# A block of attention and a sign-weight FFN on one core: three places in the hand-written order are moved, and one rounding goes from ScalarE to VectorE

## The chip, the cores and the metric

The kernel runs on one core of a Trainium2 chip. The metric is the device time in microseconds (us) of one execution. TensorE (PE) does the matrix products, ScalarE (ACT) the exponentials and most copies out of PSUM, VectorE (DVE) the row maxima and the layer norms' statistics, GpSimd (POOL) masks and subtractions, and SyncE (SP) issues most transfers. Each engine works through its own list of instructions in order and waits on semaphores; nothing reorders them at run time.

## The reference

For 16 batches of 512 tokens of width 128, in float32:

```python
x = layernorm(x + attention(x))        # 16 heads of 8, causal, three heads with a weighted region
x = layernorm(x + ffn(x))
# attention
qkv = x @ c_attn_w + c_attn_b
scores = q @ k.T / sqrt(8), causal; attn = softmax(scores)
attn = attn * mult / sum(attn * mult)  # heads 0 to 2
out = (attn @ v) @ c_proj_w + c_proj_b
# ffn: the weights are +1 or -1
h = relu(s0 * [x, -x] @ w0) * 2        # 256 -> 512
h = relu(s1 * h @ w1) * 2              # 512 -> 512
h = s2 * h @ w2                        # 512 -> 128
```

## The kernel before

The program is a pipeline over batches, written out by hand. One **iteration** n has 4 groups of 10 **steps**, written (g, t). At each step PE computes one set of scores of batch n (`scores`, into the two halves of `score_ps`), and ACT turns it into exponentials (`exp`). PE also computes the scores once more, untransposed, of the batch ahead (`max_scores`, into a ring of three banks of `max_ps`), only for their row maxima, which DVE takes (`take_max`, L681). The maxima of eight heads (a half) are split in three bf16 parts by POOL (`split_rowmax`), transposed by PE (`rowmax_transposes`, L911), copied to `rowmaxT` by DVE (`take_rowmaxT`, L703), and sent by a DMA that ACT issues (`rowmax_rows`, L577) into the rows of `stack` that `scores` reads. Half 1 of batch n is needed at step (2, 0) of iteration n, half 0 of batch n+1 at (0, 0) of iteration n+1. The products of exponentials and values (`sums`, L901) go on at steps 1, 3, 5 and 7.

All other matrix work shares two banks, `bank_ps`. The table `PLACES` names each use of a bank, the batch it belongs to relative to n, the step at which PE fills it and the step at which an engine takes it out. The uses alternate between the banks in the order of the table: `claim` makes PE wait until the use before last is taken out. Uses of a batch that does not exist are left out, and then the parities shift. The uses that matter here: `xT` (transposes of the input), `ffn1_0` to `ffn1_3` (eight matmuls each, L928 and L929, taken by ACT as `h_hi` and `full`), `rowmax1` and `rowmax0` (the transposed maxima), `tok_0` and `tok_1` (attention output turned to tokens, L825, divided by DVE, L730 and L732), `attnT` (its transpose back, taken by ACT), `proj` (the output projection, L986, taken by DVE, L784), `x1T` (the transpose of the first layer norm's result, made by POOL at L472), `ffn0_0` to `ffn0_3`. `NEGMAX_ROWS` has the steps at which ACT issues the two DMAs of maxima, `SPLIT_STEPS` those at which DVE computes a low part; apart from `x1T` DVE does so only for the last batch, POOL for the others.

The FFN's inputs are split in a high part, rounded to float32r, and the exact rest: ACT reads the bank twice, once rounded (L569) and once whole into `full` (through `take`, L548), and DVE or POOL subtracts (`low_part`, L754; `low_part_by_pool`, L444). SP issues nine DMAs `stack<-parts` of 128 KB at (2, 0), x_res and the store once half 0's maxima are out of their bank, and nine DMAs more after (3, 9).

Of the kernel before, what the change touches and what calls it, by code (L numbers as in the profile page):

```python
# [44 lines left out]

PLACES = (
    ("xT", 2, (0, 0), (0, 0)),
    ("ffn1_2", -2, (0, 1), (0, 2)),
    ("ffn1_3", -2, (0, 2), (0, 3)),
    ("q", 2, (0, 3), (0, 4)),  # L50
    ("k", 2, (0, 4), (0, 5)),
    ("ffn2T", -2, (0, 5), (0, 7)),
    ("v", 1, (0, 7), (0, 8)),
    ("ffn2", -2, (0, 9), (0, 9)),
    ("rowmax1", 0, (1, 0), (1, 1)),
    ("tok_0", -1, (1, 1), (1, 1)),
    ("tok_1", -1, (1, 2), (1, 2)),
    ("attnT", -1, (1, 4), (1, 4)),
    ("proj", -1, (1, 6), (1, 7)),
    ("x1T", -1, (2, 5), (2, 5)),  # L60
    ("ffn0_0", -1, (2, 8), (2, 8)),
# [9 lines left out]
FFN2_STEPS = ((0, 5), (0, 5), (0, 6), (0, 6))  # L71

SPLIT_STEPS = {"x1T": (2, 6), "ffn0_0": (2, 9), "ffn0_1": (3, 0), "ffn0_2": (3, 2), "ffn0_3": (3, 3),
              "ffn1_0": (3, 7), "ffn1_1": (3, 9), "ffn1_2": (0, 3), "ffn1_3": (0, 4)}

MIDDLE_STEP = (1, 0)

NEGMAX_ROWS = ((3, 5), (1, 2))

LN_STATS = ((1, 8), (2, 1))  # L80
LN_VAR = ((1, 9), (2, 2))
# [28 lines left out]
def block_kernel(nc, x, w_qkv, b_qkv, w_proj, b_proj, k0, k1, k2, s0, s1, s2, out):  # L110
# [18 lines left out]
    def live(b):  # L129
        return 0 <= b.c < B  # L130

    used_before = {FIRST: 0}
    for n in range(FIRST, LAST + 1):
        used_before[n + 1] = used_before[n] + sum(0 <= n + d < B for _, d in BANK_USES)

    def use(n, what):

        before = [d for w, d in BANK_USES[:[w for w, _ in BANK_USES].index(what)]]
        i = used_before[n.c] + sum(0 <= n.c + d < B for d in before)
        return i % 2, i // 2 + 1  # L140

    def use_of(b, what):

        return use(b + -dict(BANK_USES)[what], what)

    with ExitStack() as ctx:
        def sb(name, shape, dt=F32):
            return ctx.enter_context(nc.sbuf_tensor(name, shape, dt))

        def sem(name):  # L150
            return ctx.enter_context(nc.semaphore(name))
# [5 lines left out]
        bank_ps = ctx.enter_context(nc.psum_tensor("bank_ps", [P, 2, S], F32))  # L157
# [36 lines left out]
        attnT = sb("attnT", [P, S])  # L194
# [7 lines left out]
        full = sb("full", [P, 2, S])  # L202
        x1_hi = sb("x1_hi", [P, S], F32R)
        x1_lo = sb("x1_lo", [P, S], F32R)
        h_hi = [sb(f"h{i}_hi", [P, FT, S], F32R) for i in range(2)]
# [35 lines left out]
        recip_ready = sem("recip_ready")  # L241
        ln_step = [sem(f"ln{i + 1}_step") for i in range(2)]
        rstd_ready = [sem(f"rstd{i + 1}_ready") for i in range(2)]
        split_ready = sem("split_ready")
        stored = sem("stored")

# [10 lines left out]
        def wait_full(eng, u):  # L257
            eng.wait_ge(bank_full[u[0]], u[1])

        def wait_free(eng, u):  # L260
            eng.wait_ge(bank_free[u[0]], u[1])
# [16 lines left out]
        def last_batch(b):  # L278

            return b.c == B - 1  # L280


        def full_slot(b, k):
            return (b.c * 9 + k) % 2
# [256 lines left out]
        def _(act):  # L541
# [4 lines left out]
            def take(u, out_ap, func, **kw):  # L546
                wait_full(act, u)
                nc.scalar.activation(out_ap, bank_ps[:, u[0], :], func, **kw).then_inc(bank_free[u[0]], 1)  # L548

            def exp(n, g, t):  # L550
                act.wait_ge(scored, n.times(G * STEPS, STEPS * g + t + 1))
                if n.c == 0 and g == 0 and t == 0:
                    act.wait_ge(setup_step, 9)
                if t == 0 and not (n.c * G + g < 2):
                    act.wait_ge(summed, n.times(G, g - 1))
                nc.scalar.activation(e[g % 2][:, t, :], score_ps[:, t % 2, :], ACT.Exp,  # L556
                                     scale=SCALE).then_inc(exped, 1)
# [5 lines left out]
                nc.scalar.activation(avT[:, pair, :], av_ps[:], ACT.Copy).then_inc(av_out, 1)  # L563

            def activation_out(b, k, what, func, **kw):
                hi = x1_hi[:] if what == "x1T" else h_hi[int(what[3])][:, int(what[5]), :]
                u = use_of(b, what)
                wait_full(act, u)
                nc.scalar.activation(hi, bank_ps[:, u[0], :], func, **kw)  # L569
                if b.c * 9 + k >= 2:  # L570
                    act.wait_ge(split_ready, b.times(9, k - 1))
                take(use_of(b, what), full[:, full_slot(b, k), :], func, **kw)

            def rowmax_rows(b, half):

                wait_free(act, use_of(b, f"rowmax{half}"))
                nc.scalar.dma_start(stack[b.parity][MAX_ROW:ALL_ROWS, HALF * half:HALF * half + HALF, 0, :],  # L577
                                    rowmaxT[:]).then_inc(rowmax_in[half], 16)

            def iteration(n):  # L580
                for g in range(G):
                    for t in range(STEPS):
                        if live(n):
                            exp(n, g, t)
                        if (g, t) == NEGMAX_ROWS[0] and live(n + 1):
                            rowmax_rows(n + 1, 0)
                        if (g, t) == NEGMAX_ROWS[1] and live(n):
                            rowmax_rows(n, 1)
# [43 lines left out]
        def _(dve):  # L632
# [110 lines left out]
            def layernorm_var(b, i):  # L743
                dve.wait_ge(ln_step[i], b.times(4, 1))
                for t in range(T):
# [4 lines left out]
                nc.vector.tensor_scalar(var_eps[:, i, :].unsqueeze(2), moments[:, :, 1:2], EPS, None,  # L750
                                        ALU.add).then_inc(ln_step[i], 1)

            def low_part(b, k, hi, lo):
                nc.vector.tensor_tensor(lo, full[:, full_slot(b, k), :], hi.bitcast(F32),  # L754
                                        ALU.subtract).then_inc(split_ready, 1)

            def iteration(n):
                for g in range(G):
                    for t in range(STEPS):
                        for b, quarter, step in max_steps(n, g, t):  # L760
                            take_max(b, quarter, step)
                        for what, d, _, step in PLACES:
                            b = n + d
                            if step != (g, t) or not live(b):
                                continue
                            if what[:6] == "rowmax":
                                take_rowmaxT(b, int(what[6]))
                            if what == "v":
                                take_v(b)
                            if what[:3] == "tok":  # L770
                                normalise(b, int(what[4]))
                            if what == "ffn2":
                                u = use_of(b, what)
                                wait_full(dve, u)
                                if b.c > 0:
                                    dve.wait_ge(stored, b.times(16))
                                nc.vector.tensor_tensor(
                                    res2[:].rearrange("p t d -> p (t d)"), bank_ps[:, u[0], :],
                                    res1[:].rearrange("p t d -> p (t d)"), ALU.add).then_inc(bank_free[u[0]], 1)
                            if what == "proj":  # L780
                                u = use_of(b, what)
                                wait_full(dve, u)
                                dve.wait_ge(xres_biased, b.times(1, 1))
                                nc.vector.tensor_tensor(res1[:].rearrange("p t d -> p (t d)"), bank_ps[:, u[0], :],  # L784
                                                        x_res[:].rearrange("p t d -> p (t d)"),
                                                        ALU.add).then_inc(bank_free[u[0]], 1)
                        for what, step in SPLIT_STEPS.items():
                            b = n + dict(BANK_USES)[what]
                            if step != (g, t) or not live(b):
                                continue  # L790
                            if what == "x1T":
                                wait_free(dve, use_of(b, what))
                                low_part(b, 0, x1_hi[:], x1_lo[:])
                            elif last_batch(b):
                                layer, m = int(what[3]), int(what[5])
                                wait_free(dve, use_of(b, what))
                                low_part(b, 1 + FT * layer + m, h_hi[layer][:, m, :], h_lo[layer][:, m, :])
                        if (g, t) == LN_STATS[0] and live(n + -1):
                            layernorm_stats(n + -1, 0, res1)
                        if (g, t) == LN_STATS[1] and live(n + -2):  # L800
                            layernorm_stats(n + -2, 1, res2)
                        if (g, t) == LN_VAR[0] and live(n + -1):
                            layernorm_var(n + -1, 0)
                        if (g, t) == LN_VAR[1] and live(n + -2):
                            layernorm_var(n + -2, 1)

            run(iteration)


# [229 lines left out]
```

## Time and profile before

| | |
|---|---|
| runs | 941.05, 943.38, 946.07 us, median 943.38 us |
| profiled execution | 946.07 us, of which the span of instructions is 944.3 us |
| busy share of the span | PE 89%, DVE 66%, ACT 64%, POOL 55% |
| mean granted TensorE clock | 0.944; full in slices 9 to 38 of 40 |
| DMA | 53.16 MB, mean 56 GB/s |

A row of the timeline has the start and the duration in us, the engine, the line of the code, the operation, what it writes and reads, how many instructions were merged in it, and in brackets how long the engine idled before it and for whom. An instruction can start before the duration of the one ahead of it is over, so paces are read from start to start. The profiled execution is the longest of the three.

### The profile page before, as it was taken

How to read it: one execution, taken by the hardware profiler on the slowest of the kernel's cores; microseconds unless marked ns; L12 is line 12 of the kernel's file. 1: busy time of each engine (PE TensorE's matmuls, PEld its weight loads, DVE VectorE, ACT ScalarE, POOL GpSimd, SP SyncE). 2: the span in 40 equal slices, each digit the busy share in tenths (PEclk: the TensorE clock that was granted, in tenths of full speed). 3: DMA queues.
4: the chain of work that ended last, by engine and by line, in shares of the span. 5: the costliest groups of instructions: out<-in, count | busy, mean ns of one | idle time of the engine just before them, and what ended most of it. 6: DMA issues, size and time to landing. Idle time of an engine off the chain costs nothing.

```text
span 944.3 us, 17048 instructions
## 1 busy us (share of the span) xinstructions
PE 837.2 (89%) x5696; PEld 428.1 (45%) x5696; DVE 619.5 (66%) x2606; ACT 607.8 (64%) x1090; POOL 523.4 (55%) x760
## 2 busy tenths in 40 slices
PE   3257869999999999999999999999999999999855
PEld 1113324545555454545455454545454554544434
DVE  3274848595867768585958677685859586874032
ACT  3104647676777767777777767686776767686823
POOL 1102426575675757575756758575757667484741
PEclk9556979999999999999999999999999999999967
DMA  3655443536354654636363645546363636300000
GB/s 77 66 66 78 53 74 42 69 44 82 42 76 50 75 64 54 76 48 78 46 81 44 76 50 74 63 52 78 46 81 45 76 39 76 40 24 14 12 11 11
DMA packets 66284, 53.16 MB, mean 56 GB/s; under 512 B 4534, under 2 KB 64150, under 8 KB 66198
## 3 DMA queue, kind: packets, MB, share of 16 engines
q1 hardware_dynamic: 65334, 51.30, 43.5%
q8 instruction: 45, 0.74, 0.4%
q10 hardware_dynamic: 864, 0.79, 0.3%
q14 instruction: 41, 0.34, 0.2%
HBM read 9.24 MB, written 4.19 MB: 14 GB/s over the span
## 4 chain that ended last, share of the span: by engine, by line
PE 49%; DVE 12%; ACT 12%; DMA 11%; issue 7%; POOL 6%; SPq 2%; ACTq 0%; POOLq 0%; DVEq 0%
PE av_ps L901 9%; DMA stack<-rowmaxT 8%; PE max_ps L842 8%; PE score_ps L866 7%; PE bank_ps L928 6%; DVE max_ps L681 5%; PE bank_ps L929 5%; ACT e L556 5%; PE bank_ps L825 4%; PE bank_ps L974 3%; POOL res L472 3%; ACT full L548 3%; ACT h_hi L569 3%; DMA stack<-parts 2%; POOL rstd L464 2%
## 5 line engine op out<-in xcount | busy, mean ns | idle before, releaser
L681 DVE CUSTOM_DVE_ANT_0 max_ps<-max_ps,future 128x512 f32<-128x512 f32 (+3 forms) x1024 | 477.8, 517 | 245.4 <-PE max_ps L842 243.1
L556 ACT ACTIVATE e<-score_ps 128x512 f32<-128x512 f32 x640 | 371.0, 613 | 271.0 <-PE score_ps L866 268.9
L842 PE MATMUL max_ps<-stack 72*128 72x512 bf16 (+3 forms) x1024 | 247.7, 312 | 25.6 <-DMA stack<-parts 19.1
L866 PE MATMUL score_ps<-stack 75*128 75x512 bf16 (+3 forms) x1024 | 243.9, 302 | 28.9 <-DMA stack<-rowmaxT 20.9
L436 POOL TENSOR_SCALAR_AFFINE_SELECT e<-e 128x512 f32<-128x512 f32 x256 | 160.1, 637 | 175.7 <-ACT e L556 175.5
L444 POOL TENSOR_TENSOR h_lo<-full,h_hi 128x512 fp32r<-128x512 f32 x120 | 152.8, 1278 | 90.8 <-ACT full L548 90.8
L901 PE MATMUL av_ps<-e,vaug 128*25 128x512 f32 (+3 forms) x2048 | 189.9, 443 | 0.0
L842 PEld LDWEIGHTS max_ps<-stack 72*128 72x128 bf16 x1024 | 81.2, 99 | 160.0 <-issue 81.0
L681 DVE DVE_READ_ACCUMULATOR2_ANT rowmax<- 128x1 f32 x1024 | 143.5, 140 | 0.0
L866 PEld LDWEIGHTS score_ps<-stack 75*128 75x128 bf16 x1024 | 90.9, 98 | 107.7 <-ACT e L556 36.7
L928 PE MATMUL bank_ps<-h_hi,w 128*128 128x512 f32 x256 | 109.3, 427 | 0.2 <-ACT full L548 0.2
L929 PE MATMUL bank_ps<-h_lo,w 128*128 128x512 f32 x256 | 102.6, 401 | 0.0
L569 ACT ACTIVATE h_hi<-bank_ps,scales 128x512 fp32r<-128x512 f32 x128 | 90.8, 709 | 9.6 <-PE bank_ps L929 9.6
L548 ACT ACTIVATE full<-bank_ps,scales 128x512 f32<-128x512 f32 x128 | 91.6, 716 | 0.0
L901 PEld LDWEIGHTS av_ps<-e,vaug 128*25 128x25 f32 x2048 | 37.4, 102 | 68.3 <-issue 63.7
L472 POOL TENSOR_SCALAR res<-res,rstd,shift 128x128 f32<-128x128 f32 x128 | 63.1, 506 | 3.3
L419 POOL TENSOR_TENSOR qk<-qk,parts 128x1024 f32<-128x1024 f32 x15 | 32.1, 2139 | 56.1 <-ACT qk L548 56.1
L928 PEld LDWEIGHTS bank_ps<-h_hi,w 128*128 128x128 f32 x256 | 49.2, 192 | 25.3 <-issue 7.6
L464 POOL TENSOR_TENSOR rstd<-var_eps,minus_half 128x4 f32<-128x4 f32 x32 | 32.5, 1017 | 42.1 <-DVE var_eps L750 42.1
L929 PEld LDWEIGHTS bank_ps<-h_lo,w 128*128 128x128 f32 x256 | 49.1, 192 | 9.4
L974 PE MATMUL bank_ps<-xT,wqk 128*128 128x512 f32 x64 | 39.2, 704 | 3.8 <-ACT xT L548 3.8
L928 PE MATMUL bank_ps<-x_hi,w 128*128 128x512 f32 x64 | 32.2, 503 | 8.0 <-ACT full L548 5.8
(85 smaller groups left out, 717.3 us busy)
## 6 DMA issues: line engine op xcount, KB each, us to landing
stack<-parts SPq DMA_DIRECT2D x288, 128.0 KB
x_in<-in_L_attn_hidden_states SPq DMA_DIRECT2D x16, 256.0 KB, 16.2
x_res<-in_L_attn_hidden_states SPq DMA_DIRECT2D x16, 256.0 KB, 6.2
out_x<-res SPq DMA_DIRECT2D x16, 256.0 KB, 6.8
stack<-rowmaxT ACTq DMA_DIRECT2D x32, 24.0 KB
e<-in_L_ffn_k SPq DMA_DIRECT2D x1, 256.0 KB, 3.1
e<-in_L_attn_c_attn_w SPq DMA_DIRECT2D x1, 128.0 KB
e<-in_L_ffn_k SPq DMA_DIRECT2D x1, 128.0 KB, 3.0
```

Source lines behind the costliest of these rows:

```text
L436: last = nc.gpsimd.affine_select(out=ap, in_=ap, compare_op=ALU.is_ge, fill=0.0, base=0, pattern=[[0, 4], [1, P]], channel_multiplier=-1)
L444: nc.gpsimd.tensor_tensor(h_lo[layer][:, m, :], whole, hi.bitcast(F32), ALU.subtract).then_inc(split_ready, 1)
L472: ins = nc.gpsimd.tensor_scalar(x[:, t, :], x[:, t, :], rstd[:, i, t:t + 1], shift[:, i, t:t + 1], ALU.mult, ALU.add)
L548: nc.scalar.activation(out_ap, bank_ps[:, u[0], :], func, **kw).then_inc(bank_free[u[0]], 1)
L556: nc.scalar.activation(e[g % 2][:, t, :], score_ps[:, t % 2, :], ACT.Exp, scale=SCALE).then_inc(exped, 1)
L569: nc.scalar.activation(hi, bank_ps[:, u[0], :], func, **kw)
L681: return nc.vector.tensor_tensor_reduce(out=scored_block, in0=scored_block, in1=future[:, P * (T - 1 - qt):S], scale=1.0, scalar=NEG, op0= ...
L842: return nc.tensor.matmul(out_ap[:, col:col + width], st[0:QK_ROWS, h, 0, P * qt:P * qt + P], st[0:QK_ROWS, h, 1, 0:width], start=True, st ...
L866: return nc.tensor.matmul(out_ap[:, col:col + width], st[0:ALL_ROWS, h, 1, P * kt:P * kt + P], st[0:ALL_ROWS, h, 0, P * kt:S], start=True, ...
L901: last = nc.tensor.matmul(av_ps[32 * j:32 * j + ODD, P * kt:S], vals, src, start=(order == 0 and not odd), stop=(order == 3 and odd == 1))
L928: nc.tensor.matmul(bank, w, hi, start=(i == 0), stop=False)
L929: last = nc.tensor.matmul(bank, w, lo, start=False, stop=(i == len(pairs) - 1))
```

## The change

`ffn1_2` is filled and taken one step earlier: PE now does it at (0, 0), right behind `xT`, and ACT at (0, 1). `rowmax1` goes from ahead of `tok_0` to behind `tok_1`: PE and DVE both have it at (1, 3), and ACT issues its DMA at (1, 4) instead of (1, 2). `attnT` is taken by ACT at (1, 5) instead of (1, 4). The high part of `x1T` is no longer read from the bank by ACT: DVE makes it from `full`, waits for its own copy, and subtracts as before.

```diff
-    ("ffn1_2", -2, (0, 1), (0, 2)),
+    ("ffn1_2", -2, (0, 0), (0, 1)),
...
-    ("rowmax1", 0, (1, 0), (1, 1)),
     ("tok_0", -1, (1, 1), (1, 1)),
     ("tok_1", -1, (1, 2), (1, 2)),
-    ("attnT", -1, (1, 4), (1, 4)),
+    ("rowmax1", 0, (1, 3), (1, 3)),
+    ("attnT", -1, (1, 4), (1, 5)),
...
-              "ffn1_0": (3, 7), "ffn1_1": (3, 9), "ffn1_2": (0, 3), "ffn1_3": (0, 4)}
+              "ffn1_0": (3, 7), "ffn1_1": (3, 9), "ffn1_2": (0, 1), "ffn1_3": (0, 4)}
...
-NEGMAX_ROWS = ((3, 5), (1, 2))
+NEGMAX_ROWS = ((3, 5), (1, 4))
...
             def activation_out(b, k, what, func, **kw):
-                hi = x1_hi[:] if what == "x1T" else h_hi[int(what[3])][:, int(what[5]), :]
-                u = use_of(b, what)
-                wait_full(act, u)
-                nc.scalar.activation(hi, bank_ps[:, u[0], :], func, **kw)
+                if what[:3] == "ffn":
+                    u = use_of(b, what)
+                    wait_full(act, u)
+                    nc.scalar.activation(h_hi[int(what[3])][:, int(what[5]), :], bank_ps[:, u[0], :], func, **kw)
...
+            def high_part_of_x1(b):
+                wait_free(dve, use_of(b, "x1T"))
+                nc.vector.tensor_copy(x1_hi[:], full[:, full_slot(b, 0), :]).then_inc(hi_by_dve, 1)
+                dve.wait_ge(hi_by_dve, b.times(1, 1))
+
...
                             if what == "x1T":
-                                wait_free(dve, use_of(b, what))
+                                high_part_of_x1(b)
                                 low_part(b, 0, x1_hi[:], x1_lo[:])
```

ScalarE, from (1, 1) to (1, 8) of a middle batch, before: `e` is an exponential, the DMA that of half 1's maxima, and what an instruction waits for is in brackets.

```order
L556 ACTIVATE e<-score_ps 128x512 [waits scored] x2
L577 DMA stack<-rowmaxT 3x8x512 [waits bank1_free]
L556 ACTIVATE e<-score_ps 128x512 [waits scored] x2
L548 ACTIVATE attnT<-bank_ps 128x512 [waits bank0_full]
L556 ACTIVATE e<-score_ps 128x512 [waits scored] x5
```

The same stretch of ScalarE now:

```order
L557 ACTIVATE e<-score_ps 128x512 [waits scored] x4
L578 DMA stack<-rowmaxT 3x8x512 [waits bank1_free]
L557 ACTIVATE e<-score_ps 128x512 [waits scored]
L549 ACTIVATE attnT<-bank_ps 128x512 [waits bank0_full]
L557 ACTIVATE e<-score_ps 128x512 [waits scored] x4
```

The DMA stood two exponentials ahead of `attnT`'s copy, behind the exponential of (1, 2); now it stands behind that of (1, 4), and one exponential lies between it and the copy.

VectorE, steps (1, 1) to (1, 3), before: L681 is a row maximum and the reading of its result, L703 the copy of the transposed maxima, L730 and L732 are `tok_0` and `tok_1`.

```order
L703 COPY rowmaxT<-bank_ps 24x512 [waits rowmax_in0,bank0_full]
L730 RECIPROCAL recip<-bank_ps 128x32 [waits bank1_full]
L732 TENSOR_TENSOR attn<-bank_ps,recip 128x256 [waits recip_ready]
L681 ISA max_ps,rowmax<-max_ps,future 128x384 [waits max_scored]
L681 ISA rowmax 128x1
L681 ISA max_ps,rowmax<-max_ps,future 128x128
L681 ISA rowmax 128x1
L730 RECIPROCAL recip<-bank_ps 128x32 [waits bank0_full]
L732 TENSOR_TENSOR attn<-bank_ps,recip 128x256 [waits recip_ready]
L681 ISA max_ps,rowmax<-max_ps,future 128x384 [waits max_scored]
L681 ISA rowmax 128x1
L681 ISA max_ps,rowmax<-max_ps,future 128x128
```

The same stretch of VectorE now, from `tok_0` on:

```order
L731 RECIPROCAL recip<-bank_ps 128x32 [waits bank0_full]
L733 TENSOR_TENSOR attn<-bank_ps,recip 128x256 [waits recip_ready]
L682 ISA max_ps,rowmax<-max_ps,future 128x384 [waits max_scored]
L682 ISA rowmax 128x1
L682 ISA max_ps,rowmax<-max_ps,future 128x128
L682 ISA rowmax 128x1
L731 RECIPROCAL recip<-bank_ps 128x32 [waits bank1_full]
L733 TENSOR_TENSOR attn<-bank_ps,recip 128x256 [waits recip_ready]
L682 ISA max_ps,rowmax<-max_ps,future 128x384 [waits max_scored]
L682 ISA rowmax 128x1
L682 ISA max_ps,rowmax<-max_ps,future 128x128
L682 ISA rowmax 128x1
L704 COPY rowmaxT<-bank_ps 24x512 [waits rowmax_in0,bank0_full]
```

The copy of the maxima went from ahead of `tok_0` to behind the maxima of (1, 3); nothing else moved.

## Rows read from the trace of the kernel before

**Rows 1.** The page, part 1: busy time of each engine and its share.

```profile
PE 837.2 (89%) x5696; PEld 428.1 (45%) x5696; DVE 619.5 (66%) x2606; ACT 607.8 (64%) x1090; POOL 523.4 (55%) x760
```

**Rows 2.** The chain that ended last, 502 to 541 us: start, length, what.

```profile
511.38 0.95 PE bank_ps L986 x8
512.32 0.23 PE max_ps L842
...
531.01 7.47 DMA stack<-rowmaxT
```

**Rows 3.** Timeline, PE: the scores of (0, 0) that open three iterations.

```profile
173.40 0.39 PE L866 MATMUL score_ps<-stack 75*128 75x512 bf16 x1 [0.21 <-DMA stack<-rowmaxT]
...
381.86 0.39 PE L866 MATMUL score_ps<-stack 75*128 75x512 bf16 x1
...
797.87 0.39 PE L866 MATMUL score_ps<-stack 75*128 75x512 bf16 x1 [0.29 <-DMA stack<-rowmaxT]
```

**Rows 4.** Timeline, PE: the opening of the iteration at 433 us.

```profile
433.48 0.38 PE L866 MATMUL score_ps<-stack 75*128 75x512 bf16 x1
433.70 0.60 PE L825 MATMUL bank_ps<-ident,x_in 128*128 128x128 f32 x4
434.13 0.60 PE L842 MATMUL max_ps<-stack 72*128 72x512 bf16 x2
```

**Rows 5.** Timeline, ACT: (3, 9) ahead of it, with ffn1_1 taken out.

```profile
433.46 0.60 ACT L556 ACTIVATE e<-score_ps 128x512 f32<-128x512 f32 x1 [1.18 <-PE score_ps L866]
...
434.52 0.69 ACT L548 ACTIVATE full<-bank_ps,scales 128x512 f32<-128x512 f32 x1
```

**Rows 6.** Timeline, PE: an opening that waits for its DMA.

```profile
538.53 0.39 PE L866 MATMUL score_ps<-stack 75*128 75x512 bf16 x1 [0.95 <-DMA stack<-rowmaxT]
```

**Rows 7.** Timeline, DVE, (1, 1) to (1, 7).

```profile
506.72 0.41 DVE L703 COPY rowmaxT<-bank_ps 24x512 bf16<-24x512 bf16 x1
...
509.94 0.60 DVE L681 CUSTOM_DVE_ANT_0 max_ps<-max_ps,future 128x384 f32<-128x384 f32 x1
...
512.58 0.70 DVE L681 CUSTOM_DVE_ANT_0 max_ps<-max_ps,future 128x512 f32<-128x512 f32 x1 [0.21 <-PE max_ps L842]
```

**Rows 8.** Timeline, ACT: the DMA of half 1, and attnT.

```profile
507.16 0.75 ACTq L577 DMA_DIRECT2D stack<-rowmaxT  x1
...
510.13 0.59 ACT L548 ACTIVATE attnT<-bank_ps 128x512 f32<-128x512 f32 x1
```

**Rows 9.** Timeline, PE: tok_1, then proj.

```profile
507.18 0.66 PE L825 MATMUL bank_ps<-ident,avT 128*128 128x128 f32 x4 [0.24 <-DVE rowmaxT L703]
...
511.21 1.11 PE L986 MATMUL bank_ps<-wp,attnT 128*128 128x128 f32 x8
```

**Rows 10.** Timeline, ACT: the DMA of half 0 and the exponential behind it.

```profile
531.01 0.73 ACTq L577 DMA_DIRECT2D stack<-rowmaxT  x1
531.79 0.60 ACT L556 ACTIVATE e<-score_ps 128x512 f32<-128x512 f32 x1 [0.18 <-PE score_ps L866]
```

**Rows 11.** Timeline, ACT, (2, 5) to (2, 8): x1T and ffn0_0.

```profile
520.43 0.60 ACT L569 ACTIVATE x_hi<-bank_ps 128x512 fp32r<-128x512 f32 x1 [0.80 <-PE bank_ps L825]
520.92 0.59 ACT L548 ACTIVATE full<-bank_ps 128x512 f32<-128x512 f32 x1
...
523.46 0.69 ACT L569 ACTIVATE h_hi<-bank_ps,scales 128x512 fp32r<-128x512 f32 x1
```

**Rows 12.** Timeline, DVE: the low part of x1.

```profile
521.54 0.69 DVE L754 TENSOR_TENSOR x_lo<-full,x_hi 128x512 fp32r<-128x512 f32 x1
```

**Rows 13.** Timeline, PE: ffn0_0.

```profile
522.38 0.47 PE L928 MATMUL bank_ps<-x_hi,w 128*128 128x512 f32 x1
```

**Rows 14.** Timeline, POOL: the two layer norms' last step.

```profile
517.93 1.75 POOL L472 TENSOR_SCALAR res<-res,rstd,shift 128x128 f32<-128x128 f32 x4
...
521.64 2.22 POOL L472 TENSOR_SCALAR res<-res,rstd,shift 128x128 f32<-128x128 f32 x4
```

**Rows 15.** Busy time by stretch: PE, PEld, DVE, ACT, POOL, PEclk, DMA share, GB/s.

```profile
506.00:510.00 4.00, 3.76 (x32) 2.21 (x32) 3.93 (x20) 1.76 (x4) 3.75 (x3) 1.00 0.04 10
...
534.00:538.00 4.00, 3.58 (x25) 2.16 (x19) 2.31 (x13) 2.81 (x6) 2.48 (x3) 1.00 0.81 113
```

More of the change, by code:

```diff
@@ L243, in block_kernel @@
         rstd_ready = [sem(f"rstd{i + 1}_ready") for i in range(2)]
+        hi_by_dve = sem("hi_by_dve")
         split_ready = sem("split_ready")
```

## The prediction

> **What bounds the kernel now.** I read the page first, then the chain of waits, then one iteration of the timeline, engine by engine. On the page PE is busy for 89% of the span and DVE, ACT and POOL for 66, 64 and 55% [rows 1]; averages of that kind hide that the bound changes hands. The timeline of an iteration in the steady middle has four stretches. From (0, 0) to about (0, 8) PE works without a gap while DVE and ACT idle up to 2.5 us at a time: PE is the bound. From (0, 8) to (1, 6) DVE is busy without a gap and PE is held to its pace; at (1, 7) it idles 0.21 us because PE's row-maximum scores come behind `proj` [rows 7, 9]. From there the chain goes through the projection, the first layer norm and POOL to `x1T` [rows 2]; from x1T to (3, 5) ACT is busy without a gap. Then PE is the bound again until the opening scores of the next iteration, which may wait for the DMA of half 0's maxima: 0.95 us of PE's idle time in one case [rows 6], none in others [rows 4].
>
> The iterations are alike to a few hundredths except for that last wait. The twelve periods between the first and the last start of [rows 3] take 624.47 us, 52.04 us each. The one from 381.86 [rows 3] to 433.48 [rows 4] shows no DMA wait and takes 51.62. So the wait for half 0's DMA costs 0.42 us per iteration on average.
>
> **ffn1_2 one step earlier.** No work is added, but the bank counts. The order in the table is ffn1_1, xT, ffn1_2, so ffn1_2 needs the bank of ffn1_1, and ACT gives that up only at the end of (3, 9). In the iteration without a DMA wait ACT ends it at 434.52 + 0.69 = 435.21 [rows 5]. PE now gets to ffn1_2 right behind the four transposes of xT, at 434.13, where it went on with row-maximum scores before [rows 4]. That is a stall of 1.08 us, and with some 0.05 us for the semaphore 1.13. Behind PE's waiting instruction stand the scores of (0, 1), the sums and everything else of the stretch in which PE is the bound, so nothing hides it. ACT cannot be earlier: its exponential of (3, 9) starts only when PE's scores are there (it idled 1.18 us for them [rows 5]). Where the DMA is late, PE comes to xT later by the same amount, and the bank wait shrinks: the two together are the larger of 1.13 and the DMA wait, which reaches about 1.1. So this stretch costs 1.13 instead of 0.42, **0.71 us more per iteration**. It holds in the 12 iterations that have both an xT and an ffn1_2 (n from 2 to 13; without xT the parity shifts and ffn1_2 gets the bank of ffn1_0, free for long): +8.5 us. The bounds: 0 if the bank were free, 1.13 x 12 = 13.6 in an execution whose DMAs were never late.
>
> **rowmax1 behind tok_1, and attnT at (1, 5).** Removed: PE's wait for the copy of the maxima ahead of tok_1 (0.24 us of idle time [rows 9]). But DVE is the bound there, and the same work stands ahead of its step (1, 7) as before; what PE gains is at most the 0.21 us that DVE idles there [rows 7], with its read-out some 0.3.
>
> Added: a wait on ACT. The copy of the maxima now stands behind the maxima of (1, 3) on DVE. Everything ahead of it is the same as what stood ahead of the end of (1, 3) before, copy included, so the copy ends where that stretch ended: 509.94 [rows 7], plus some 0.07 until its result is out, 510.01. Before it ended at 506.72 + 0.41 = 507.13 and ACT issued the DMA at 507.16 [rows 7, 8]. Now ACT's DMA starts at 510.04. It occupies ACT's queue for 0.75 us [rows 8], to 510.79; behind the other DMA the next exponential started 0.05 us after such an issue was over [rows 10]. Behind the DMA on ACT are queued the exponential of (1, 5), then attnT's copy. The exponential starts at 510.84; ACT starts its next tile 0.49 us after one (520.43 to 520.92 in [rows 11]), so attnT's copy starts at 511.33, lasts 0.59 [rows 8] and ends at 511.92, and PE's proj, which waits for it, starts at 511.98. Before it started at 511.21 [rows 9], and ACT had copied attnT from 510.13 on [rows 8]. **+0.77 us per iteration**, on the chain [rows 2]: row maxima of (1, 7), layer norm, x1T and (by the scores of (1, 9)) SP's next transfers all stand behind proj. Fifteen iterations have it (n from 1 to 15): +11.5 us. From below: if the issue did not hold the exponential, the copy would still end at 510.04 + 0.49 + 0.59 = 511.12 at the earliest and proj would not move; the DVE's idle time would be gained, -0.3 x 15 = -4.5 us. From above: four hand-overs between engines lie on this path, each read here at 0.03 to 0.06 us; with twice that for each it would be 1.0 x 15 = 15 us.
>
> The DMA of half 1 itself is issued 2.9 us later and is needed at (2, 0), at about 514.6, 4.6 us after its issue. The DMA of half 0 takes 7.47 us in the chain [rows 2], but under a DMA share of 0.81; around 507 us the share is 0.04 [rows 15]. I take it as hidden.
>
> **The high part of x1 by DVE.** Removed from ACT: one ACTIVATE, at a pace of 520.92 - 520.43 = 0.49 us [rows 11], ahead of a stretch in which ACT is the bound. Added to DVE: a copy of 128x512 from float32 to float32r, which no row shows. The nearest are the 512-column copy of the maxima, 0.41 us [rows 7], and the subtraction over the same tile, 0.69 [rows 12]. I take 0.5, and 0.03 for its own semaphore. DVE reaches this place at 521.54, when full is just there [rows 11, 12]; that full is 0.49 earlier does not help. So the low part ends 0.45 to 0.75 us later than 522.23, and PE's ffn0_0, at 522.38 before [rows 13], starts at about 522.8. ACT takes ffn0_0 at 523.46 [rows 11], when it has just finished its other work; PE's delay of 0.4 arrives at 523.5 to 523.8. The 0.49 us that ACT saved is idle time ahead of it. Result: 0.04 to 0.31 us later, and POOL, whose layer norm runs at the same time, may add. **+0.2 us** x 15 = +3 us, with -0.49 x 15 = -7 below (if DVE were early) and +0.75 x 15 = +11 above.
>
> POOL's four multiplications take 1.75 us alone and 2.22 beside DVE's subtraction, which reads two tiles of SBUF [rows 14, 12]. The Trainium skill, SBUF — State Buffer, "Who interferes with whom", has the mechanism: DVE and GpSimd share a pair of ports, held exclusively for a whole instruction by a copy in a two-port mode. The trace agrees as far as it goes; by that rule the new copy either holds POOL up further or waits for one multiplication, which would put this term at its upper end. By the Trainium skill, VectorE: DVE Perf Modes, "The perf-mode tier table", a float32 copy within SBUF runs at two elements a cycle; an estimate from that page is 0.42 us for 512 columns, and the term would then be +0.04 x 15 = 0.6 us.
>
> **Sum.** 946.07 (the profiled execution, span 944.3 plus 1.8 around it) + 8.5 + 11.5 + 3 = 969.1 us. That execution is the longest of three, and the three differ by more than I can find room for outside the DMA wait. An execution with less of it pays more for the bank: the sum of the two is set by the bank in any case. So the median after lies little below the profiled sum, not 23 us above 943.38 (966.4): I take **968 us**, 2.6% above the median before. The tail (last batch alone) saves 0.49 and spends 0.5 in x1T: nothing.
>
> **Rivals.** (1) *ACT's queue takes the DMA for nothing* (chance 0.15): the issue runs beside the exponentials, proj does not move. For it: at (1, 2) no exponential was due during the issue; against it: [rows 10]. 946 + 8.5 - 4.5 + 3 = 953 us. (2) *Relief of ACT decides* (faster; 0.07): if DVE reaches x1's copy before full is there, ACT's stretch shortens by 0.49 (-7), the stalls at tok_1 and L911 go (-4.5), and the bank of ffn1_1 is free in time because ACT is ahead at (3, 9). The last would need ACT 1.1 us earlier there, against the 1.18 us that it idles for PE [rows 5]. 946 - 12 = 934 us; it decides from the point where DVE's queue has 0.5 us of slack at (2, 6). (3) *The same without the free bank* (0.08): 934 + 8.5 = 943 us, no change. (4) *Half 1's DMA comes late too* (0.05): if it took 7 us where it now has 4.6, every (2, 0) would stall 2.5 us: 969 + 15 x 2.5 = 1006 us. That is against the DMA share of 0.04 [rows 15].
>
> **How the numbers follow.** The forecast has 0.65, the rivals 0.15, 0.07, 0.08 and 0.05. The range reaches to rival 1 below and takes the bounds of the x1 term above (+8 us): 951 to 977. A difference of 0.5% is about what measurements of this kernel can tell from none. Slower by more: 0.65 + 0.15 + 0.05 = 0.85; within: 0.08; faster: 0.07.
>
> **What would show it.** After: PE waits at L928's line for ACT's full, 12 times, up to 1.1 us, while its idle time before the opening scores stays; the periods become equal, at 53.7 us; PE idles about 1.3 us ahead of proj for ACT's attnT; the row-maximum of (1, 7) on DVE idles about 1 us instead of 0.21; ACT idles ahead of ffn0_0's take. The prediction is wrong if the exponential of (1, 5) starts before the DMA's issue is over, if ffn1_2 starts within 0.1 us of xT's end, or if the copy takes under 0.4 us and ACT's stretch from x1T on shortens.

## The result, and the profile after

The changed kernel takes 968.01 us (median of 4 runs, 966.39 to 969.23) against 943.32 us before (941.05 to 946.07): 1.026 times as long, 95% interval 1.023 to 1.030. Slower was forecast, at 968. The profiled execution took 968.65 us, with a span of 966.9. One execution further down, of the last experiment, counts as slow, being over 1.5% above the fastest of its kernel, and its ratio leaves it out.

The page, part 1, answers to [rows 1]; below it the first line of its part 4, the chain that ended last, by engine:

```profile
PE 838.0 (87%) x5696; PEld 431.6 (45%) x5696; DVE 625.9 (65%) x2622; ACT 601.2 (62%) x1074; POOL 523.9 (54%) x760
...
PE 55%; DVE 24%; ACT 6%; DMA 5%; issue 5%; SPq 2%; POOL 1%; ACTq 1%; POOLq 0%; DVEq 0%
```

PE does the same work (838.0 us for 837.2) in 22.6 us more. ACT has 16 instructions fewer, DVE 16 more. The added time is idle time of PE.

The opening of an iteration that has no DMA wait, PE, answers to [rows 4]; then ACT ahead of it, which answers to [rows 5]:

```profile
443.87 0.38 PE L872 MATMUL score_ps<-stack 75*128 75x512 bf16 x1
444.09 0.60 PE L831 MATMUL bank_ps<-ident,x_in 128*128 128x128 f32 x4
445.66 0.50 PE L934 MATMUL bank_ps<-h_hi,w 128*128 128x512 f32 x1 [0.97 <-ACT full L549]
```

```profile
443.85 0.60 ACT L557 ACTIVATE e<-score_ps 128x512 f32<-128x512 f32 x1 [1.18 <-PE score_ps L872]
...
444.91 0.69 ACT L549 ACTIVATE full<-bank_ps,scales 128x512 f32<-128x512 f32 x1
```

ffn1_2 stands behind xT and starts 1.14 us after PE's next row-maximum scores started before (1.79 us after the opening scores, for 0.65), when ACT's full is out at 445.60. The waits of PE for this (second line), and for the other two places, over the steady middle (170 to 850 us; total, times, longest):

```profile
PE bank_ps L992 <- ACT attnT L549: 12.8, 13, 1.0
PE bank_ps L934 <- ACT full L549: 8.9, 12, 1.0
PE bank_ps L934 <- DVE x_lo L760: 9.1, 12, 0.8
```

The kernel before has no line for attnT or x_lo, and the longest of its waits for full is 0.3 us.

The second place as the chain of waits shows it, from DVE's copy of the maxima to proj (start, length):

```profile
522.79 0.28 DVE rowmaxT L704
523.09 0.73 ACTq L578
523.87 0.60 ACT e L557
524.47 0.50 ACT attnT L549
525.10 1.13 PE bank_ps L992 x8
```

This is the path of the prediction, link by link. The timeline rows that answer to [rows 7 and 9], DVE and PE (the view of PE ends at 525.5 us and so has three of the eight matmuls):

```profile
522.65 0.41 DVE L704 COPY rowmaxT<-bank_ps 24x512 bf16<-24x512 bf16 x1
...
526.48 0.70 DVE L682 CUSTOM_DVE_ANT_0 max_ps<-max_ps,future 128x512 f32<-128x512 f32 x1 [1.11 <-PE max_ps L848]
```

```profile
525.10 0.57 PE L992 MATMUL bank_ps<-wp,attnT 128*128 128x128 f32 x3 [0.98 <-ACT attnT L549]
```

DVE idles 1.11 us at (1, 7) where it idled 0.21. The third place, DVE, ACT and PE from (2, 5) on, answers to [rows 11 to 13]:

```profile
535.38 0.41 DVE L756 CAST x_hi<-full 128x512 fp32r<-128x512 f32 x1
535.82 0.82 DVE L760 TENSOR_TENSOR x_lo<-full,x_hi 128x512 fp32r<-128x512 f32 x1
```

```profile
534.37 0.60 ACT L549 ACTIVATE full<-bank_ps 128x512 f32<-128x512 f32 x1 [0.83 <-PE bank_ps L831]
...
537.54 0.69 ACT L570 ACTIVATE h_hi<-bank_ps,scales 128x512 fp32r<-128x512 f32 x1 [0.38 <-PE bank_ps L935]
```

```profile
536.79 0.47 PE L934 MATMUL bank_ps<-x_hi,w 128*128 128x512 f32 x1 [0.76 <-DVE x_lo L760]
```

Full is out at 534.97; DVE comes to the copy at 535.38 because it is still in the row maxima. PE waits 0.76 us for the low part, and ACT's relief has become 0.38 us of idle time ahead of ffn0_0's copy.

### The profile page after: what moved, and what is told of

Its sections match the earlier page's. It is cut to its first block, busy times and chain, and to the rows that moved or that the text cites. A ratio compares the mean times of both kernels' runs of the same rounds, so it can differ in the third digit from the quotient of the medians.

```text
span 966.9 us, 17048 instructions
## 1 busy us (share of the span) xinstructions
PE 838.0 (87%) x5696; PEld 431.6 (45%) x5696; DVE 625.9 (65%) x2622; ACT 601.2 (62%) x1074; POOL 523.9 (54%) x760
## 4 chain that ended last, share of the span: by engine, by line
PE 55%; DVE 24%; ACT 6%; DMA 5%; issue 5%; SPq 2%; POOL 1%; ACTq 1%; POOLq 0%; DVEq 0%
DVE max_ps L682 11%; PE max_ps L848 10%; PE av_ps L907 9%; PE bank_ps L934 9%; PE bank_ps L935 8%; PE score_ps L872 8%; PE bank_ps L980 3%; DMA stack<-rowmaxT 2%; DMA stack<-parts 2%; DVE stats L741 2%; DVE rowmax L682 2%; ACT e L557 2%; PE bank_ps L992 2%; PE bank_ps L949 2%; PE bank_ps L969 2%
## 5 line engine op out<-in xcount | busy, mean ns | idle before, releaser
L682 DVE DVE_READ_ACCUMULATOR2_ANT rowmax<- 128x1 f32 x1024 | 140.7, 137 | 0.0
```

The source lines that it names most:

```text
L682: return nc.vector.tensor_tensor_reduce(out=scored_block, in0=scored_block, in1=future[:, P * (T - 1 - qt):S], scale=1.0, scalar=NEG, op0= ...
```

## The experiments

Each time is compared with runs of the kernel before on the same chip, whose median stands in brackets. In the table "period" is the time from one start of the opening scores to the next: the shortest one (no DMA wait), and the mean of the twelve between n = 2 and n = 14 in the profiled execution. "proj" is its start after the opening scores of n = 8, left out where a stall at ffn1_2 can lie between the two. The periods come from one execution of each kernel, the medians from 4 to 12. Where PE waits for the bank at ffn1_2, behind the opening scores, the shortest period is not one without a wait; there the starts of proj follow each other evenly: at 53.80 to 53.84 us in the change, 52.73 to 52.77 with ffn1_2 only, 53.17 to 53.21 in the change with the DMA at (1, 6).

| kernel | median, us (before) | ratio, 95% interval | shortest / mean period | proj |
|---|---|---|---|---|
| before | 943.3 | | 51.62 / 52.04 | 25.42 |
| the change | 968.0 (943.3) | 1.026, 1.023 to 1.030 | 53.48 / 53.80 | |
| ffn1_2 only | 953.8 (944.8) | 1.010, 1.007 to 1.012 | 51.95 / 52.75 | |
| rowmax1 and attnT only | 957.9 (944.8) | 1.014, 1.012 to 1.017 | 52.47 / 52.79 | 26.29 |
| x1's high part only | 946.2 (944.8) | 1.001, 0.998 to 1.003 | 51.80 / 51.99 | 25.43 |
| rowmax1, DMA at (1, 6) | 947.8 (944.8) | 1.004, 1.002 to 1.006 | 51.87 / 52.16 | 25.68 |
| the same, attnT at (1, 4) | 941.5 (944.2) | 0.996, 0.994 to 0.998 | 51.32 / 51.68 | 25.14 |
| x1 on DVE at (2, 5) | 943.7 (944.2) | 0.999, 0.997 to 1.002 | 51.32 / 51.83 | |
| ffn1_2, ffn1_1 at (3, 8) | 944.0 (944.2) | 0.999, 0.997 to 1.001 | 51.52 / 51.93 | |
| x1's copy twice | 949.1 (944.2) | 1.005, 1.003 to 1.008 | 52.02 / 52.13 | |
| the change, DMA at (1, 6) | 960.8 (945.8) | 1.015, 1.012 to 1.019 | 52.31 / 53.21 | |
| both gains together | 938.6 (945.8) | 0.992, 0.989 to 0.995 | 51.01 / 51.63 | 25.12 |
| the same, SP early | 942.4 (945.8) | 0.996, 0.993 to 0.998 | 51.02 / 51.78 | |
| the change mended | 937.4 (945.8) | 0.988, 0.985 to 0.992 | 50.92 / 51.61 | |

**Each part alone.** First ffn1_2.

```diff
-    ("ffn1_2", -2, (0, 1), (0, 2)),
+    ("ffn1_2", -2, (0, 0), (0, 1)),
...
-              "ffn1_0": (3, 7), "ffn1_1": (3, 9), "ffn1_2": (0, 3), "ffn1_3": (0, 4)}
+              "ffn1_0": (3, 7), "ffn1_1": (3, 9), "ffn1_2": (0, 1), "ffn1_3": (0, 4)}
```

> Only ffn1_2 moved to (0, 0) and (0, 1), the rest as before. Theory (ffn1_2 waits for the bank of ffn1_1, 1.13 us less the wait for half 0's DMA, 12 iterations): +8.5 us, 952 us, and PE waits at L928 for ACT's full up to 1.1 us. Rival (the bank is free in time and the move costs nothing): 943 us.

The low part of ffn1_2, which POOL computes, moves with it from (0, 3) to (0, 1). Measured +9.0 us (953.8 for the 952 expected), mean period +0.71. PE, the opening without a DMA wait:

```profile
435.24 0.60 PE L825 MATMUL bank_ps<-ident,x_in 128*128 128x128 f32 x4
436.81 0.50 PE L928 MATMUL bank_ps<-h_hi,w 128*128 128x512 f32 x1 [0.97 <-ACT full L548]
```

The rival is out. Then rowmax1:

```diff
-    ("rowmax1", 0, (1, 0), (1, 1)),
...
-    ("attnT", -1, (1, 4), (1, 4)),
+    ("rowmax1", 0, (1, 3), (1, 3)),
+    ("attnT", -1, (1, 4), (1, 5)),
...
-NEGMAX_ROWS = ((3, 5), (1, 2))
+NEGMAX_ROWS = ((3, 5), (1, 4))
```

> Only rowmax1 behind tok_1, its DMA at (1, 4), attnT's copy at (1, 5). Theory (the DMA, held until DVE's copy of the maxima, and its issue of 0.75 us stand ahead of attnT's copy on ACT, 15 iterations): +11.5 us, 955 us. Rival (the issue holds nothing on ACT): 939 to 943 us.

Measured +13.1 us (957.9 for the 955 expected). ACT, then PE:

```profile
514.62 0.76 ACTq L577 DMA_DIRECT2D stack<-rowmaxT  x1
515.42 0.60 ACT L556 ACTIVATE e<-score_ps 128x512 f32<-128x512 f32 x1 [1.07 <-PE score_ps L866]
515.92 0.59 ACT L548 ACTIVATE attnT<-bank_ps 128x512 f32<-128x512 f32 x1
```

```profile
516.65 1.13 PE L986 MATMUL bank_ps<-wp,attnT 128*128 128x128 f32 x8 [1.00 <-ACT attnT L548]
```

The exponential of (1, 5) starts 0.04 us after the issue's end; its releaser in brackets, PE's scores, is the last semaphore event, not what held it. Proj is 0.86 us late per iteration. Third, the high part of x1 by DVE (the last three pieces of the diff of the change):

> Only the high part of x1 on DVE. Theory (ACT's 0.49 us become idle time ahead of ffn0_0's copy, because the low part comes later): 0 to +0.3 us per iteration, of which the wait for half 0's DMA may swallow a part: 943 to 947 us. Rival (ACT's relief decides): 936 us. Rival (POOL's multiplications hold the copy up): 950 us and more.

Measured 1.4 us more, within noise. The shortest period is 0.18 us longer, the mean one no longer: the DMA wait, mean less shortest, is 0.19 us instead of 0.42. That fits a landing that does not move with this stretch, so that a later arrival only shortens the wait.

The three add up: 9.0 + 13.1 + 1.4 = 23.5 us for 24.7, and the mean periods' 0.71 + 0.75 - 0.05 = 1.41 for 1.76. The difference is the third part and the DMA wait: with the bank's wait present, nothing is hidden behind the DMA any more, so the 0.18 of the third and the full 0.86 of the second (0.75 in the mean) count. The starts of proj bear this out, though no run has ffn1_2 with just one of the other two: 52.74 with ffn1_2 only, and 52.74 + 0.86 + 0.18 = 53.78 for 53.82 in the change.

**What in the second part costs.** Only the DMA's place altered:

```diff
-NEGMAX_ROWS = ((3, 5), (1, 4))
+NEGMAX_ROWS = ((3, 5), (1, 6))
```

> As the run with rowmax1 alone, but ACT issues the DMA of half 1 at (1, 6), behind attnT's copy. Theory (the place of the issue on ACT is what costs): attnT's copy is no longer held, proj starts 0.1 to 0.3 us earlier than before the change: 939 to 942 us. Rival (the late copy of the maxima on DVE, or its bank, is what costs): 950 to 955 us.

A miss: 3.0 us slower than before, not faster. Proj comes 0.6 us earlier than with the DMA at (1, 4), but still 0.26 later than before. attnT's copy now stands behind the exponential of (1, 5), and that one waits for scores which PE computes behind the transposes of attnT. ACT, then PE:

```profile
507.70 0.60 ACT L556 ACTIVATE e<-score_ps 128x512 f32<-128x512 f32 x1 [0.44 <-PE score_ps L866]
508.19 0.59 ACT L548 ACTIVATE attnT<-bank_ps 128x512 f32<-128x512 f32 x1
508.60 0.76 ACTq L577 DMA_DIRECT2D stack<-rowmaxT  x1
```

```profile
506.60 0.63 PE L825 MATMUL bank_ps<-ident,attn 128*128 128x128 f32 x4
...
507.28 0.38 PE L866 MATMUL score_ps<-stack 75*128 75x384 bf16 x2
...
508.93 1.13 PE L986 MATMUL bank_ps<-wp,attnT 128*128 128x128 f32 x8 [0.37 <-ACT attnT L548]
```

So the step from (1, 4) to (1, 5) has a price of its own, which the prediction had not taken apart. Back at (1, 4), with the DMA at (1, 6):

```diff
-    ("attnT", -1, (1, 4), (1, 5)),
+    ("attnT", -1, (1, 4), (1, 4)),
```

> rowmax1 behind tok_1, the DMA at (1, 6), and attnT's copy back at (1, 4), ahead of the exponential of (1, 5). Theory: in the run with the DMA at (1, 6) and attnT's copy at (1, 5) proj started 0.25 us later than before, because that copy stood behind one exponential (0.49 us) more; here it starts 0.3 us earlier than before, and the whole is 939 to 941 us. Rival (tok_1 and attnT on PE are late for another reason): no earlier than 944 us.

```profile
506.52 0.60 ACT L556 ACTIVATE e<-score_ps 128x512 f32<-128x512 f32 x1 [0.93 <-PE score_ps L866]
507.12 0.60 ACT L548 ACTIVATE attnT<-bank_ps 128x512 f32<-128x512 f32 x1
507.61 0.59 ACT L556 ACTIVATE e<-score_ps 128x512 f32<-128x512 f32 x1
508.45 0.60 ACT L556 ACTIVATE e<-score_ps 128x512 f32<-128x512 f32 x1 [0.25 <-PE score_ps L866]
508.46 0.76 ACTq L577 DMA_DIRECT2D stack<-rowmaxT  x1
```

The copy starts 0.6 us after the exponential of (1, 4), and the issue runs while an exponential does; nothing waits behind it, since the next one is due later. Proj is 0.28 us earlier than before, as the bound of 0.3 from DVE's idle time said, and the kernel is 0.4% faster. Of the 1.15 us of proj between the run with rowmax1 alone and this order, moving the DMA gave 0.61 and then attnT's step 0.54; the other order, with attnT back first, was not run.

**The bank.** With ffn1_2 moved, ACT takes ffn1_1 one step earlier:

```diff
-    ("ffn1_1", -1, (3, 8), (3, 9)),
+    ("ffn1_1", -1, (3, 8), (3, 8)),
```

> ffn1_2 moved as in the change, and ffn1_1 taken by ACT at (3, 8) instead of (3, 9), so that its bank is free 0.5 us or more earlier. Theory (the bank of ffn1_1 is what PE waits for): the stall shrinks by the exponential of (3, 9) and the wait for its scores, from 1.13 to about 0; 943 to 946 us. Rival (the order of PE's own work is what costs): 952 us as with ffn1_2 alone.

```profile
432.45 0.60 PE L825 MATMUL bank_ps<-ident,x_in 128*128 128x128 f32 x4
433.07 0.50 PE L928 MATMUL bank_ps<-h_hi,w 128*128 128x512 f32 x1
```

ffn1_2 starts 0.62 us after xT's first transpose, for 1.57. With the bank free in time the cost is gone (mean period 51.93 us for 52.04 before). Whether taking ffn1_1 earlier gains something by itself was not run.

**DVE's copy.** Twice instead of once (the first into the tile of the low part, which is overwritten):

```diff
+                nc.vector.tensor_copy(x1_lo[:], full[:, full_slot(b, 0), :])
                 nc.vector.tensor_copy(x1_hi[:], full[:, full_slot(b, 0), :]).then_inc(hi_by_dve, 1)
```

> The high part of x1 on DVE, with a second copy of the same size ahead of it (into the tile of the low part, which is overwritten): doubles the suspected cost. Theory (DVE's copy is on the path to ffn0_0): 0.35 us more per iteration than with one copy, less what the DMA wait swallows: 949 to 952 us. Rival (the copy is beside the path): as with one, 946 us.

Measured 949.1 us, the shortest period 0.22 longer than with one copy. The second copy takes 0.33 us more of DVE, and the low part behind it is shorter by 0.08 us:

```profile
520.33 0.41 DVE L756 CAST x_lo<-full 128x512 fp32r<-128x512 f32 x1
520.66 0.41 DVE L757 CAST x_hi<-full 128x512 fp32r<-128x512 f32 x1
521.11 0.74 DVE L761 TENSOR_TENSOR x_lo<-full,x_hi 128x512 fp32r<-128x512 f32 x1
```

DVE's copy is on the path. The 0.22 us is less than the 0.35 expected. Now one copy, but a step earlier on DVE:

```diff
-SPLIT_STEPS = {"x1T": (2, 6), ...
+SPLIT_STEPS = {"x1T": (2, 5), ...
```

> The high part of x1 on DVE, and its place on DVE one step earlier, (2, 5): ahead of the row maxima of (2, 6). Theory (only DVE's place in line, 0.5 us behind full, kept ACT's relief from counting): the low part is done 0.6 us earlier than in the run with x1 alone, ACT's stretch from x1T on gets 0.4 us shorter, and the wait for half 0's DMA, whose landing does not move, takes back part of it: 0 to -0.4 us per iteration against before, 938 to 943 us. Rival (the port shared with POOL decides): 946 us or more.

```profile
520.25 0.43 DVE L756 CAST x_hi<-full 128x512 fp32r<-128x512 f32 x1 [0.25 <-ACT full L549]
520.71 0.69 DVE L760 TENSOR_TENSOR x_lo<-full,x_hi 128x512 fp32r<-128x512 f32 x1
```

DVE now waits for full, and ACT's ffn0_0 copy follows its other work without a gap. The shortest period is 51.32, 0.3 shorter than before; the mean only 0.2, since the DMA wait grew. The time, 943.7 us, is just above the 938 to 943 expected and cannot be told from before.

**Together.** The change with the DMA alone moved to (1, 6):

> The whole change with one place altered: ACT issues half 1's DMA at (1, 6), behind attnT's copy. Theory (the terms add up): proj 0.6 us earlier per iteration, 15 iterations, 9 us less than the change: 959 us. Rival (with the other two parts present another wait takes its place): 964 us and more.

960.8 us: 15.0 above its kernel before where the change is 24.7 above, 9.7 less for the 9 forecast. Then the two parts that gain, with ffn1_2 left alone:

> rowmax1 behind tok_1 with the DMA at (1, 6) and attnT's copy at (1, 4), and the high part of x1 on DVE at (2, 5); ffn1_2 as before. Theory: up to the scores of (3, 9) the iteration gets 0.3 us shorter by each part, 0.6 together; the wait for half 0's DMA grows by the second part and takes back half or more of that: 0.4 to 0.5 us per iteration against before, 936 to 940 us. Rival (both parts help the same wait): 941 us.

938.6 us, 0.8% faster than before. What remains is the DMA wait. The waits of PE for it between 170 and 850 us, before and here:

```profile
PE score_ps L866 <- DMA stack<-rowmaxT: 3.6, 6, 1.0
```

```profile
PE score_ps L872 <- DMA stack<-rowmaxT: 6.1, 9, 1.2
```

Its mean is 51.63 - 51.01 = 0.62 us per iteration for 0.42. To see what holds this DMA, SP's x_res and store are let go earlier:

```diff
-                if live(n + 1):
-                    wait_free(sp, use_of(n + 1, "rowmax0"))
```

> As the run before it, and SP no longer holds x_res and the store back until half 0's maxima are out of their bank, so both are issued some 7 to 10 us earlier. Theory (half 0's DMA lands late because these two transfers, issued in the same microsecond, share the engines with it): it lands sooner, the iterations come near the 51.0 us without a DMA wait, 931 to 935 us. Rival (the nine transfers of stack, issued at (2, 0), hold it up, whatever else is queued): as the run before it, or slower.

The forecast for the first theory missed: 942.4 us, mean period 0.15 longer. SP issues x_res and the store at 519.36 and 522.83, before half 0's DMA, and the DMA share of the four microseconds around its issue (at 527.43 and at 529.65) falls from 0.78 to 0.58:

```profile
526.00:530.00 4.00, 3.97 (x31) 2.46 (x30) 2.68 (x13) 2.62 (x5) 3.00 (x3) 1.00 0.78 91
```

```profile
529.00:533.00 4.00, 3.97 (x34) 2.22 (x32) 2.77 (x16) 2.23 (x5) 2.20 (x3) 1.00 0.58 61
```

Yet PE waits more for it (7.6 us in all between 170 and 850 us, for 6.1). But a transfer counts its semaphore up as its parts land, and these updates in the trace show that only half of each transfer moved earlier. Each has 16 updates: eight of x_res and of the store came by 525.01, the other eight between 535.37 and 536.84, just ahead of half 0's DMA, which landed at 537.04. It is so in every iteration from n = 3 to 13. The half that moved away does not hold the DMA; about the other half this run says nothing. The nine transfers of stack, issued from 513.32 on, gave their last update at 535.08, and in the run before at 533.12, ahead of a landing at 534.43. That they hold half 0's DMA fits, and was not tried by itself.

Last, the whole change with its three waits mended (DMA at (1, 6), attnT at (1, 4), x1 at (2, 5), ffn1_1 at (3, 8)):

> The whole change with its three places mended: half 1's DMA at (1, 6) and attnT's copy at (1, 4), the high part of x1 at (2, 5), ffn1_1 taken at (3, 8) so that ffn1_2 at (0, 0) finds its bank free. Theory (the three waits are all that made the change slow): 937 to 941 us. Rival (something else in the change costs): 945 us and more.

937.4 us: 1.2% faster than before. Its executions lie further apart (930 to 939 us, and one of 947), so that it beats the version without ffn1_2's move is not shown.

## Why the prediction was right, and where its steps were off

**Result.** 968.01 for a forecast of 968; the rivals of 953, 934, 943 and 1006 us are out. That agreement is partly luck: the terms of ffn1_2 and rowmax1 were too low (8.5 for 9.0, 11.5 for 13.1), that of x1 was too high (3 for 1.4 alone, or 2.7 by the shortest period), and going from 966.4 to 968 was a judgement, not a sum.

**ffn1_2.** The stall was put at 1.13 us, less the DMA wait, 0.71 on average in 12 iterations, +8.5 us. The mean period gave 0.71, the run alone +9.0 us. The claim that the two waits together are the larger of both shows in the starts of proj of the changed kernel, which follow each other at 53.80 to 53.84 us; the opening scores do not (53.48 to 54.34), because the stall falls behind them, and there the prediction named the wrong mark. It also fits that the median after lay above the one before plus the terms (966.4). The executions do not lie closer together for it: 23 of the changed kernel range from 963.7 to 977.0 us. Two more signs missed: PE's idle time before the opening scores did not stay but fell, from 3.6 to 1.4 us between 170 and 850 us, and PE idled 1.0 us ahead of proj, not 1.3.

**rowmax1 and attnT.** +0.77 us was forecast, 0.86 measured. Every time of the chain but the last link was met within 0.02 us. The mis-sized term is the hand-over from ACT to PE ahead of proj, put at 0.06: attnT's copy ends at 524.36 + 0.59 = 524.95 and PE starts at 525.10, 0.15 us. The step that failed is the attribution: the prediction gave it all to the DMA's issue and to the wait ahead of it, and said that without them proj would not move. With the DMA out of the way proj was still 0.26 us late, and attnT's own place behind the exponential of (1, 5) was worth 0.54. The prediction had that exponential start at 510.04, 24.24 us after the opening scores at 485.80; with the DMA away it started at 24.44, held by its scores on PE, and the hand-over took its 0.15 again. The gain from the stall at tok_1 is there and had been bounded rightly at 0.3 (0.28).

**x1's high part.** Forecast 0.5 us for the copy and +0.2 per iteration. The copy took 0.41, the low part 0.82 instead of 0.69, and ffn0_0 came to ACT later by what cost 0.18 us of the shortest period. The row of the other 512-column copy was the right one. Missing in the term: alone, it does not count, as the DMA wait takes it; in the whole change it does, as the bank's wait has taken the DMA's place. The prediction added it without saying which of the two it assumed.

**The shared port.** POOL's four multiplications take 1.75 us undisturbed, 2.22 beside the low part [rows 14], and 2.31 beside the copy and the low part. One by one they show more. The first two before, then the first two after:

```profile
521.64 0.92 POOL L472 TENSOR_SCALAR res<-res,rstd,shift 128x128 f32<-128x128 f32 x1
522.55 0.45 POOL L472 TENSOR_SCALAR res<-res,rstd,shift 128x128 f32<-128x128 f32 x1
```

```profile
535.52 0.59 POOL L473 TENSOR_SCALAR res<-res,rstd,shift 128x128 f32<-128x128 f32 x1
536.10 0.87 POOL L473 TENSOR_SCALAR res<-res,rstd,shift 128x128 f32<-128x128 f32 x1
```

Before, the first starts 0.10 us behind DVE's subtraction and takes 0.47 us longer than the 0.45 of an undisturbed one. After, the first starts 0.14 us behind the copy and takes 0.14 longer; the subtraction starts while this one runs and takes 0.82 instead of 0.69; the second starts 0.28 us behind the subtraction and takes 0.42 longer. One step earlier on DVE the subtraction starts first, 0.12 us ahead of the first multiplication, and keeps its 0.69. So whichever starts second is held, each time for what the other has left less 0.12 to 0.16 us; the copy, always first, was not held. This agrees with the Trainium skill, SBUF — State Buffer, "Who interferes with whom", by which whoever issues first has the shared pair for its whole instruction; it says this of a copy in a two-port mode, and that a VectorE instruction with two inputs in SBUF contends as well. DVE was held for 0.13 us alone, and the term did not go to the upper end that the prediction tied to the rule. The estimate of 0.42 us for the copy, from the Trainium skill, VectorE: DVE Perf Modes, "The perf-mode tier table", agrees with the 0.41 of the row.

**Half 1's DMA.** The stretch from proj to the scores of (2, 0) kept its length; with the issue at (1, 6), at 508.46 and so 0.21 us behind proj's start where it stood 4.05 ahead of it [rows 8, 9], no wait appeared either. By the semaphore updates the transfer lands 2.7 us after its issue, and the scores of (2, 0) start 3.4 us after proj, so 0.5 us is left at this place.

## What to carry to other kernels

A DMA trigger on a compute engine's queue is an instruction in line: when it waits for another engine's result, what stands behind it waits too, so it belongs behind the next step that someone else waits for, at the latest place from which its transfer still lands in time. Moving a use of a rotating buffer one place earlier moves it next to the release of the use before last: look up who releases that one, and when. And work that is taken from a busy engine counts only if the result of its new owner is ready when the old one was; here one step in the new owner's line made 0.5 us of difference.

## What had not been expected of the hardware

The 512-column float32 to float32r copy on VectorE takes 0.41 us, as long as a copy of bf16 out of PSUM, and 0.43 when it starts right on a semaphore. A start of PE on ACT's copy can follow its end by 0.15 us (attnT to proj) or 0.06 (full to ffn1_2, 445.60 to 445.66). A transfer of 24 KB landed 2.7 us after its issue where the DMA share was 0.04, and 6.6 us after it (median, 3.7 to 7.5) where it was 0.8. With half of two transfers of 256 KB gone from beside it, it landed no sooner (median 7.0 and 7.2 us).
